# Stacking three evidence products of 77 rows into two, with rows moved by DMA, in a mixture layer

**Trace summary.** How to read it: one execution, slowest core, us unless ns; L and a number is a source line. 1 busy time by engine, 2 the same in 40 slices (tenths; PEclk the granted TensorE clock), 3 DMA queues, 4 the chain that set the end, 5 groups by cost and what they waited for, 6 DMA issues and landing times. The chain is left out here.

```text
span 1834.1 us, 25778 instructions
## 1 busy us (share of the span) xinstructions
PE 1348.0 (73%) x9181; PEld 711.4 (39%) x9181; DVE 1231.3 (67%) x3100; ACT 741.7 (40%) x1092; POOL 516.6 (28%) x382
## 2 busy tenths in 40 slices
PE   2586957778677787878886764454457997999997
PEld 2432711112311113325564542233234647655565
DVE  8567398884888856675538566995995874434443
ACT  0243125667056673345423232663662222333431
POOL 6344035001030004332306542773672600000000
PEclk9765868999789997658995857557558998799998
DMA  5422601000500003311033523003003200000000
GB/s 176 118 62 52 147 3 55 7 7 10 115 3 7 7 7 83 84 34 32 1 91 76 143 34 76 4 11 68 4 10 125 65 1 12 1 1 12 12 13 12
DMA packets 57857, 81.75 MB, mean 45 GB/s; under 512 B 18557, under 2 KB 29058, under 8 KB 57474
## 3 DMA queue, kind: packets, MB, share of 16 engines
q1 hardware_dynamic: 39826, 49.41, 10.0%
q10 hardware_dynamic: 14352, 19.15, 5.8%
q0 software_dynamic: 3552, 11.54, 2.0%
HBM read 52.05 MB, written 17.25 MB: 38 GB/s over the span
## 5 line engine op out<-in xcount | busy, mean ns | idle before, releaser
L1087 ACT ACTIVATE area<-psum 128x1024 f32<-128x1024 f32 (+1 forms) x352 | 345.7, 1028 | 378.0 <-PE psum L731 317.6
L1373 DVE TENSOR_REDUCE mhalves<-psum 128x2 f16<-128x1024 f32 x256 | 307.1, 1225 | 40.9 <-PE psum L674 35.2
L758 PE MATMUL psum<-area,vs 128*32 128x512 f32 (+1 forms) x1408 | 232.1, 739 | 5.6 <-ACT area L1087 5.5
L731 PE MATMUL psum<-qs,ks 49*128 49x512 f16 (+1 forms) x640 | 140.3, 450 | 68.7 <-DMA qs<-mt 24.2
L1728 POOL TENSOR_SCALAR vare<-mv 128x8 f32<-128x8 f32 x16 | 3.9, 245 | 573.1 <-DVE mv L1326 573.1
L674 PE MATMUL psum<-ks,qs 49*128 49x512 f16 x512 | 109.7, 429 | 72.1 <-ACT area L1087 48.9
L719 PE MATMUL psum<-identf,vs 128*77 128x128 f32 x256 | 63.1, 428 | 120.8 <-POOL vs L1785 120.8
L533 PE MATMUL psum<-ht,wm 128*128 128x512 f16 x576 | 130.6, 388 | 14.3 <-ACT area L1114 8.4
L731 PEld LDWEIGHTS psum<-qs,ks 49*128 49x128 f16 (+1 forms) x640 | 32.1, 104 | 264.5 <-issue 117.0
L1764 POOL MEMSET qs<- 1x4096 uint32 x10 | 35.0, 3503 | 331.1 <-PE psum L731 314.6
L1375 DVE TENSOR_REDUCE m<-psum 128x8 f16<-128x616 f32 (+1 forms) x96 | 88.3, 935 | 48.6 <-PE psum L682 47.8
(11 more groups left out here) (215 smaller groups left out, 2487.8 us busy)
## 6 DMA issues: line engine op xcount, KB each, us to landing
scratch<-area SPq DMA_DIRECT2D x28, 512.0 KB, 5.2
qs<-scratch ACTq DMA_DIRECT2D x90, 128.0 KB, 4.7
ht<-onorm SPq DMA_DIRECT2D x288, 32.0 KB, 2.0
ks<-scratch ACTq DMA_DIRECT2D x36, 128.0 KB, 7.0
qs<-scratch SPq DMA_DIRECT2D x30, 128.0 KB, 3.7
stage<-in_L_xcond_w_m_dram POOLq DMA_DIRECT2D x12, 256.0 KB, 3.3
stage<-in_L_xcond_e_w_dram POOLq DMA_DIRECT2D x12, 256.0 KB, 3.0
wm<-in_L_xcond_w_ada_dram SPq DMA_DIRECT2D x1, 2304.0 KB, 11.2
```

Of the source, the lines that this page charges most:

```text
L731: mm = pe.matmul(sl[k][0:nk, j * 512:(j + 1) * 512], ks[lo:lo + HALF, 2 * p + j, at_:at_ + nk], qs[lo:lo + HALF, p, qh * 512:(qh + 1) * 51 ...
L758: mm = pe.matmul(o[32 * c:32 * c + 32, :], vs[0:nk, vt, 2 * p + j, :], e[qh][0:nk, j, :], start=(kt == 0), stop=(kind != "self" or kt == T ...
L1087: act.activation(pr[0:nk, n % RP, :], src[0:nk, :], ACT.Exp, scale=SCALE).then_inc(free(("s", a, b, i)), 1)
L1373: dve.tensor_reduce(mhalves[:, p % 2, n, :, t:t + 1], src, AX.X, ALU.max, negate=True).then_inc(free(("p1", a, b, p, u)), 1)
```

**Old kernel.**

| | value |
|---|---|
| TensorE busy (matmul) | 1348.0 us, 73% |
| VectorE busy | 1231.3 us, 67% |
| ScalarE busy | 741.7 us, 40% |
| mixture layer, from its first transposes to the end | 1540 to 1834 us |
| granted TensorE clock, 1575 to 1590 us | 0.53 |
| granted TensorE clock, 1590 to 1600 us | 0.68 |
| granted TensorE clock, 1600 to 1610 us | 1.00 |
| TensorE waits, 1598 to 1834 us | 15.4 us in 6 waits, the longest 3.4 us |

**Computes.**

```python
nx = _layer_norm(x, ln_gamma, ln_beta)
weights = softmax(einsum('bth,bph->btp', nx @ Wq, bank @ Wk) * H ** (-0.5))   # bank: 77 rows
evidence = einsum('btp,bph->bth', weights, bank @ Wv)
combined = concatenate([nx, evidence, anchor], axis=-1)
router_probs = softmax(combined @ router_W + router_b)
h = silu(einsum('btc,ecr->bter', combined, e_w1) + e_b1)                       # 3 x 512 columns
routed = sum((einsum('bter,erh->bteh', h, e_w2) + e_b2) * router_probs[..., None])
g = sigmoid(silu(combined @ gate_w1 + gate_b1) @ gate_w2 + gate_b2)            # 256 columns more
return x + g * (routed @ out_w + out_b)
```

**Change tried.** The three evidence products become two. Their 3 x 77 = 231 rows of contraction are laid into 128 and 103: SyncE copies rows of `vw` and `wt3` with DMA, inside SBUF, in two steps of which the second waits for the first. TensorE waits for these copies before each router. The token products of the first two slots (`early3`, four chunks of six products) go ahead of the first router and their evidence products follow it; the second router goes behind the third slot of the first part.

```diff
-                out.extend(("hidden3", b_, r, j) for j in range(4 if i else 0, 7))
+                for j in range(4 if i else 0, 7):
+                    out.append(("hidden3", b_, r, j))
+                    if (i, j) == (0, 2):
+                        out.append(("router", 1))
...
-                       + [("evidence", b) for b in range(B)] + [("router", b) for b in range(B)])
+                       + [("evidence", b) for b in range(B)] + [("early3", j) for j in range(2)] + [("router", 0)])
...
-        vw = waf[0:S, 0:B * VWN].bitcast(F16).rearrange("p (s b n) -> p s b n", s=2, b=B)
+        vw_all = waf[:, 0:B * (VWN + 1)].bitcast(F16).rearrange("p (s b n) -> p s b n", s=2, b=B)[:, :, :, 0:VWN]
+        vw = vw_all[0:S]
...
-        wt3 = [v.bitcast(F16).rearrange("p (s n) -> p s n", s=2) for v in (wm[0:S, 3200:3200 + L], wm[0:S, 512:512 + L])]
+        wt3_all = [v.bitcast(F16).rearrange("p (s n) -> p s n", s=2) for v in (wm[:, 3200:3200 + L], wm[:, 512:512 + L])]
+        wt3 = [v[0:S] for v in wt3_all]
+        REST = P - S
+        BOTH = S + S - REST
+        def stacked(b, n_at, t_at):
+            return [(vw_all[:, 0, b, n_at], wt3_all[b][:, 0, t_at]), (vw_all[0:BOTH, 1, b, n_at], wt3_all[b][0:BOTH, 1, t_at])]
...
             def router(b):
-                emptied(pe, ("wt3", b))
+                stacked_in(b)
                 pe.wait_ge(sem("wrs"), 1)
-                emptied(pe, ("vw", B - 1, 1))
-                emptied(pe, ("vw", B - 1, 0))
-                emptied(pe, ("vw", 0, 1))
-                emptied(pe, ("vw", 0, 0))
                 k = open_slot(pe, ("lg3", b))
                 for t in range(TB):
                     lo = t * P
-                    mm = accumulate3(sl[k][:, 4 * t:4 * t + NE],
-                                     [(hl(hts[:, b], c, slice(lo, lo + P)), hl(wrs, c)) for c in range(CC)]
-                                     + [(hl(wt3[b], slice(lo, lo + P)), hl(vw, b, slice(NX, VWN)))])
+                    mm = accumulate(sl[k][:, 4 * t:4 * t + NE],
+                                    split3([(hl(hts[:, b], c, slice(lo, lo + P)), hl(wrs, c)) for c in range(CC)])
+                                    + [(e, v) for v, e in stacked(b, slice(NX, VWN), slice(lo, lo + P))])
                 mm.then_inc(sem(f"full{k}"), 1)
 
-            def hidden3(b, r, j):
-
-                lo = r * 512
-                if (b, r, j) == (0, 0, 0):
+            def stacked_in(b):
+                pe.wait_ge(sem(f"vws{b}"), at(f"vws{b}", "all"))
+                pe.wait_ge(sem(f"wts{b}"), at(f"wts{b}", "all"))
+            early = {}
+            def early3(j):
+                if j == 0:
                     pe.wait_ge(sem("sp_moe"), at("sp_moe", "all"))
-                k = open_slot(pe, ("h3", b, r, j))
+                early[j] = open_slot(pe, ("h3", 0, 0, j))
                 for n in range(2):
                     ch = 2 * j + n
-                    mm = accumulate3(sl[k][:, n * 512:(n + 1) * 512],
-                                     [(hl(w3["nx"], c, slice(ch * P, (ch + 1) * P)), hl(hts[:, b], c, slice(lo, lo + 512)))
-                                      for c in range(CC)]
-                                     + [(hl(vw, b, slice(ch * P, (ch + 1) * P)), hl(wt3[b], slice(lo, lo + 512)))])
+                    tokens3(sl[early[j]][:, n * 512:(n + 1) * 512], 0, 0, ch)
+            def tokens3(dst, b, lo, ch):
+                for i, (l, r) in enumerate(split3([(hl(w3["nx"], c, slice(ch * P, (ch + 1) * P)), hl(hts[:, b], c, slice(lo, lo + 512)))
+                                                   for c in range(CC)])):
+                    pe.matmul(dst, l, r, start=(i == 0), stop=False)
+            def evidence3(dst, b, lo, ch):
+                for i, (l, r) in enumerate(stacked(b, slice(ch * P, (ch + 1) * P), slice(lo, lo + 512))):
+                    mm = pe.matmul(dst, l, r, start=False, stop=(i == 1))
+                return mm
+            def hidden3(b, r, j):
+                lo = r * 512
+                ahead = (b, r) == (0, 0) and j in early
+                k = early[j] if ahead else open_slot(pe, ("h3", b, r, j))
+                for n in range(2):
+                    ch = 2 * j + n
+                    dst = sl[k][:, n * 512:(n + 1) * 512]
+                    if not ahead:
+                        tokens3(dst, b, lo, ch)
+                    mm = evidence3(dst, b, lo, ch)
...
+            def moved(name, b, v, to, at_to, of, at_of, n):
+                sp.dma_start(v[at_to:at_to + n, to], v[at_of:at_of + n, of]).then_inc(sem(f"{name}{b}"), mark(f"{name}{b}", "all", by=16))
+            def prep3(part):
+                for b in range(B) if part == "values" else ():
+                    for g in range(2):
+                        emptied(sp, ("vw", b, g))
+                    v = vw_all[:, :, b, :]
+                    moved("vws", b, v, 0, S, 1, 0, REST)
+                    moved("vws", b, v, 1, S, 0, REST, S - REST)
+                    sp.wait_ge(sem(f"vws{b}"), 32)
+                    moved("vws", b, v, 1, 0, 0, 0, REST)
+            def evidence(b):
+                emptied(sp, ("wt3", b))
+                v = wt3_all[b]
+                moved("wts", b, v, 0, S, 0, 0, REST)
+                moved("wts", b, v, 1, S, 1, REST, S - REST)
+                sp.wait_ge(sem(f"wts{b}"), 32)
+                moved("wts", b, v, 1, REST, 0, REST, S - REST)
...
```

More of the change, by code:

```diff
@@ L536, in accumulate3, with split3 @@
             def accumulate3(dst, pairs):
-                return accumulate(dst, [x_ for (lh, ll), (rh, rl) in pairs for x_ in ((lh, rh), (lh, rl), (ll, rh))])
+                return accumulate(dst, split3(pairs))
+            def split3(pairs):
+                return [x_ for (lh, ll), (rh, rl) in pairs for x_ in ((lh, rh), (lh, rl), (ll, rh))]
             def hl(v, *at_):
@@ L890, in router @@
                 mm.then_inc(sem(f"full{k}"), 1)
+            def stacked_in(b):
[4 more added lines that the diff above has]
+                if j == 0:
+                    pe.wait_ge(sem("sp_moe"), at("sp_moe", "all"))
+                early[j] = open_slot(pe, ("h3", 0, 0, j))
+                for n in range(2):
+                    ch = 2 * j + n
+                    tokens3(sl[early[j]][:, n * 512:(n + 1) * 512], 0, 0, ch)
@@ L892, in hidden3 @@
             def hidden3(b, r, j):
                 lo = r * 512
-                if (b, r, j) == (0, 0, 0):
-                    pe.wait_ge(sem("sp_moe"), at("sp_moe", "all"))
-                k = open_slot(pe, ("h3", b, r, j))
+                ahead = (b, r) == (0, 0) and j in early
+                k = early[j] if ahead else open_slot(pe, ("h3", b, r, j))
                 for n in range(2):
                     ch = 2 * j + n
-                    mm = accumulate3(sl[k][:, n * 512:(n + 1) * 512],
-                                     [(hl(w3["nx"], c, slice(ch * P, (ch + 1) * P)), hl(hts[:, b], c, slice(lo, lo + 512)))
-                                      for c in range(CC)]
-                                     + [(hl(vw, b, slice(ch * P, (ch + 1) * P)), hl(wt3[b], slice(lo, lo + 512)))])
+                    dst = sl[k][:, n * 512:(n + 1) * 512]
+                    if not ahead:
+                        tokens3(dst, b, lo, ch)
+                    mm = evidence3(dst, b, lo, ch)
@@ L949, in _ @@
                    "up": lambda m, b: mlp(m, b, False),
-                   "down": lambda m, b: mlp(m, b, True), "prep3": prep3, "scores3": scores3, "evidence": evidence, "router": router,
+                   "down": lambda m, b: mlp(m, b, True), "prep3": prep3, "scores3": scores3, "evidence": evidence, "router": router, "early3": early3,
                    "hidden3": hidden3, "probs3": probs3, "experts3": experts3, "routed3": routed3, "gated3": gated3}
@@ L1183, in _ @@
                    "post": lambda a, b: None, "up": lambda m, b: mlp(m, b, False),
-                   "down": lambda m, b: mlp(m, b, True), "prep3": prep3, "scores3": scores3, "evidence": evidence, "router": router,
+                   "down": lambda m, b: mlp(m, b, True), "prep3": prep3, "scores3": scores3, "evidence": evidence, "router": router, "early3": lambda j: None,
                    "hidden3": hidden3, "probs3": probs3, "experts3": experts3, "routed3": routed3, "gated3": gated3}
@@ L1979, in _ @@
                    "proj": proj, "attn": attn, "post": post, "up": lambda m, b: mlp(m, b, False),
-                   "down": lambda m, b: mlp(m, b, True), "prep3": lambda part: None, "scores3": lambda b: None, "evidence": lambda b: None,
-                   "router": lambda b: None, "hidden3": hidden3, "probs3": probs3, "experts3": experts3, "routed3": routed3, "gated3": gated3}
+                   "down": lambda m, b: mlp(m, b, True), "prep3": prep3, "scores3": lambda b: None, "evidence": evidence,
+                   "router": lambda b: None, "early3": lambda j: None, "hidden3": hidden3, "probs3": probs3, "experts3": experts3, "routed3": routed3, "gated3": gated3}
```

**After the run.** New time over old: 0.994, so faster.

The changed kernel takes 1826.81 us (median of 11 runs, 1825.06 to 1832.72) against 1837.97 us before: ratio 0.994, 95% interval 0.9924 to 0.9957. Measured a second time, beside the experiments, it took 1830.05 us (10 runs) against 1836.93 us: ratio 0.9965, interval 0.9945 to 0.9985. It is faster, by 11.2 and by 6.9 us; both intervals allow 8 to 10 us.

The account below looks back on a forecast made before the run. TensorE was taken to bound the mixture layer. Removing 56 products saves 12.1 us; 0 to 1.5 us of waiting and up to 1.5 us from an earlier clock were called even, giving 1825.8 us, range 1820 to 1832.

Parts of the forecast that it names:

- 56 products removed are worth 12.1 us, all on TensorE's path: Mixture layer: evidence products fall from 168 to 112; 56 at 0.217 us each save 12.1 us of TensorE's time.
- The fixed waits between the stages: Mixture layer: the last stage follows the last chunk, and these waits stay as they were.
- Taller operands cost nothing: Evidence products of 128 and 103 rows instead of 77 keep the 0.217 us pitch, as token products of 128 rows do.
- The row moves are covered but for 0 to 1.5 us: Ahead of the first router: 24 token products cover the weights' two-step move, leaving 0 to 1.5 us of waiting.
- priced at 4 to 7.5 us from issue: Weights' move after the transposes: two steps in sequence, each 2.0 to 3.7 us, so 4 to 7.5 us with issue.
- counted as 6.7 us of cover: Token products put ahead: first nine 3.45 us at the lower clock, 15 more at 0.217 us, making 6.7 us.
- taken as moved by then: Value rows were to move while TensorE is on the anchor products, before the weights' move.
- Dense work that starts sooner brings the clock back sooner, up to 1.5 us: Start of hidden work: dense work some 4 us sooner may restore the clock, worth up to 1.5 us, evening the wait.
- The second router's place costs ScalarE two table loads that its slack takes up: Second router among hidden chunks: two more table loads of 1.28 us each, absorbed by half a microsecond slack a chunk.
- The number: Whole kernel: 1825.8 us, 12.2 below the median; chance of faster by over 0.5% 0.77, within 0.5% 0.18, slower 0.05.

Follow-up runs that it names:

- the stacking alone: Two stacked products with the moves, both routers in their old place and no token products ahead, against the changed kernel: 1837.91 us, ratio to before 1.0008.
- The order alone: New order of the work with three evidence products of 77 rows and no rows moved, against the changed kernel: 1834.61 us, ratio to before 0.9994.

**Why the prediction was right, and which term was wrong.**

The kernel became faster because TensorE, which sets the time in the mixture layer, has 56 products of 512 columns less to do. At the pitch of 0.217 us that the trace of before shows, that is 12.1 us. It is measured between two kernels that both have the new order of the work and no moves of rows. From the first evidence transpose (TensorE's transposing of the softmax weights, just ahead of the work that was changed) to the end, the one with two products took 12.5 us less than the one with three (233.97 against 246.49 us). This is the main cause; some 0.4 us of the 12.5 are the routers, which lose a small product each in eight places (their groups start 0.200 us apart, not 0.225).

The moves of rows took more than half of it back: between the changed kernel and the one without moves lie 7.8 and 8.7 us in two traces. The new order by itself gave 2.5 us. So from that transpose on the changed kernel is 12.5 + 2.5 - 7.8 or 8.7 = 7.2 or 6.3 us faster; these are steps from trace to trace, so that they add up proves nothing more. The times fell by 6.9 us in one measurement, which is what the traces give, and by 11.2 us in the other. That is 4 us more than they give, and the 7.2 us lie just below its interval, 7.9 to 14.0 us. No trace shows a place for the 4 us, and they stay open.

Point by point:

- *56 products removed are worth 12.1 us, all on TensorE's path.* Right. The three stretches of the layer from expert product to expert product, 14 products less in each, became 3.0 us shorter: 55.53 to 52.52 us, 57.22 to 54.19 us, and 55.53 to 52.52 us again in the second trace (54.19 in the first, where 36 products after a wait ran at the lower clock); and 14 x 0.217 is 3.0. The fixed waits between the stages, 2.5 and 3.4 us, stayed.
- *Taller operands cost nothing.* Right. The chunk with products of 128 and 103 rows has a pitch of 1.73 us for eight, so 0.217 again. The Trainium skill, page "TensorE: Matmul & The Clock Gate", section "LDWEIGHTS (loading the stationary operand)", says that a weight load depends on its columns and not on its rows; the trace agrees, 99 ns at 77 rows and 101 ns at 103 and 128.
- *The row moves are covered but for 0 to 1.5 us.* Wrong, and this is the step that failed: TensorE stood idle for 5.62 us. The moves of the weights were priced at 4 to 7.5 us from issue, by transfers of 32 and 128 KB elsewhere in the kernel, and as if alone in their queue; they took 8.94 us to the first router. The 24 token products put ahead were counted as 6.7 us of cover, as if the moves began with them. They took 5.34 us, because the clock was already up, and the first move was issued 2.02 us after the first of them, so only 3.3 us of the moves were covered. Behind this are the value rows, which were taken as moved by then: their last move was issued 0.7 us ahead of the first of the weights. With the value moves left out, the weights' first move came 0.91 us after the first token product, the moves took 6.56 us and the wait was 1.64 us. And the value moves were that late because of their shape: in windows where a move of 51 rows ran out, the 16 DMA engines were 0.18 to 0.21 busy; with each issued as 48 and 3 rows the share reached 0.98, and the wait fell to 0.96 us. The Trainium skill, page "DMA: Bandwidth & Descriptors", section "Why a DMA increments its semaphore by 16 and not by 1", says that a copy goes to the largest number of engines, up to 16, that divides the slowest dimension of its source and of its destination. By that rule 51 rows get 3 engines and 48 get 16; 3 of 16 is a share of 0.19 (an estimate from the page), and the trace agrees.
- *Dense work that starts sooner brings the clock back sooner, up to 1.5 us.* The clock was back sooner, and then it was lost again; that the 24 token products brought it back is not shown. Before, it rose at 1596.5 us, 3.1 us into the hidden work. In the six traces with the token products right behind the transposes it was up within 1.4 us of the first of them, but in two of the six it rose 0.2 and 0.35 us ahead of it, and with the stacking alone, where no token product stands there, it rose as the transposes ended. Then TensorE stood idle, and the granted clock went from 1.00 to 0.50, from 2.4 to 1.2 GHz, and stayed there for some 6 us of work. The idle time of 5.62 and 5.52 us is most of the 7.4 and 8.9 us that the moves cost up to the first expert product. The other 1.7 us of the first trace are the slow clock after the wait; of the 3.3 us of the second, some 0.9 are a slow clock ahead of it, where the token products took 6.05 us.
- *The second router's place costs ScalarE two table loads that its slack takes up.* Right, though the slack is 0.35 us a chunk at the new pitch of 1.73 us, not the half microsecond counted. With the moves left out, TensorE waits for ScalarE only once, for 0.2 us, between the first router and the last hidden chunk of the first part.
- *The number.* 1825.8 us was forecast and 1826.81 measured, and that it is so near is in part luck. The moves cost some 8 us, not at most 1.5, and the order gave 2.5, not at most 1.5, so the prediction's sum with the measured terms is a gain of 6 to 7 us and not 12.2. The second measurement, 1830.05 us, is what that gives; the first fell further than the traces account for.

That the order and the stacking need each other is shown from both sides. The stacking alone took 1837.91 us, no gain over 1836.93: without products to put ahead, TensorE waits 9.25 and 2.99 us for the moves, and that uses up the 12 us. The order alone took 1834.61 us.

**What to carry to other kernels.**

Where, as here, matmuls of 77, 103 and 128 rows start at the same pitch, filling the rows of the contraction removes whole products, and the pitch between starts is their price. But the moves that fill the rows must be priced as they will run: with what stands ahead of them in the same queue, and by how many rows each moves. And cover counts only from the moment when the move is issued, at the pace that the covering work will have then. Before leaning on cover, look at the DMA engines' busy share while such a transfer runs; a share that stays at 0.2, as here, is a reason to try another split of the rows.

**What the runs showed of the hardware that was not expected.**

- Copies of 51 rows inside SBUF left the 16 DMA engines 0.18 to 0.21 busy at 72 to 86 GB/s while one ran out (1588 to 1590 us); the same rows as 48 and 3 reached 0.98 and 194 GB/s in half a microsecond with nothing else under way.
- A wait can cost more than its length: after 5.6 us of idle TensorE the granted clock had fallen to 0.50, and the eight products behind took 3.57 us where they took 1.90 us without the wait.
- After a shorter wait it differs from trace to trace: behind the same wait of 2.51 us, 36 expert products took 5.77 us in one trace of the changed kernel and 4.10 us in the other.
- GpSimd memsets of 4.2 us together, started within 0.1 us of VectorE's eight normalisations, stretched these from 2.68 to 6.21 us, on other tiles; one memset of 3.1 us stretched them to 5.50 us.
